# Window attention and a gated scan: residual kept by image columns, two gates in 64x64 tiles, results written by VectorE

**Trace summary.** The page is one execution under the profiler, slowest core; times in us unless marked ns, Lnnn a source line. Parts: engine busy times, 40 slices in busy tenths (PEclk is TensorE's granted clock), DMA queues, the critical chain, the costliest instruction groups (busy, mean ns, idle before and its releaser), DMA issues.

```text
span 355.7 us, 15764 instructions
## 1 busy us (share of the span) xinstructions
PE 322.4 (91%) x6970; PEld 208.1 (59%) x6970; DVE 261.9 (74%) x439; ACT 236.2 (66%) x445; POOL 131.5 (37%) x118
## 2 busy tenths in 40 slices
PE   4947889999999999999999999999976999996994
PEld 3733436766767676767667677677544344432563
DVE  0863258978978888788889898888567499998262
ACT  2336457667766685776677677767528699896393
POOL 2004254664456446544654664564124000000000
PEclk9986699999999999999999999999998799998999
DMA  8500000000000000000000000000000000000023
GB/s 223 193 0 2 0 5 5 4 4 4 4 5 5 4 5 4 6 2 6 5 4 5 4 4 4 6 4 4 4 3 2 0 1 0 0 2 0 29 89 118
DMA packets 9106, 6.77 MB, mean 19 GB/s; under 512 B 464, under 2 KB 8784, under 8 KB 9040
## 3 DMA queue, kind: packets, MB, share of 16 engines
q1 hardware_dynamic: 8768, 5.65, 5.2%
q10 hardware_dynamic: 272, 0.13, 0.1%
HBM read 3.68 MB, written 2.10 MB: 16 GB/s over the span
## 4 chain that ended last, share of the span: by engine, by line
PE 74%; DVE 13%; ACT 7%; issue 4%; DMA 1%; POOL 0%; SPq 0%; DVEq 0%
PE st_both L756 16%; DVE rden L595 9%; PE num_den L835 6%; PE bank L856 5%; PE num_den L846 5%; PE bank L866 5%; PE bank L936 4%; PE st_both L769 4%; PE bank L821 3%; PE bank L814 3%; PE s_both L708 3%; PE st_both L925 3%; PE s_both L740 2%; PE s_both L880 2%; PE s_both L944 2%
## 5 line engine op out<-in xcount | busy, mean ns | idle before, releaser
L300 POOL TENSOR_TENSOR arena<-kT,mat 128x512 bf16<-128x512 f32 x64 | 65.3, 1041 | 112.8 <-ACT kT L369 112.8
L350 ACT ACTIVATE arena<-st_both 128x1024 f32<-128x1024 f32 x64 | 65.6, 1024 | 60.5 <-PE st_both L769 60.1
L588 DVE TENSOR_REDUCE neg_max<-s_both 128x16 bf16<-128x1024 f32 x64 | 78.4, 1224 | 30.4 <-PE s_both L740 29.8
L756 PE MATMUL st_both<-arena,kT 32*64 32x256 f32 x1024 | 73.0, 395 | 3.1 <-ACT arena L350 2.5
L595 DVE RECIPROCAL rden<-num_den 128x128 f32<-128x128 f32 x64 | 60.8, 953 | 16.0 <-PE num_den L846 14.8
L304 POOL TENSOR_TENSOR arena<-qT,mat 128x1024 f32<-128x1024 f32 x32 | 60.6, 1894 | 0.0
L835 PE MATMUL num_den<-arena 128*32 128x64 f32 x2048 | 41.8, 221 | 3.6 <-issue 1.3
L756 PEld LDWEIGHTS st_both<-arena,kT 32*64 32x64 f32 x1024 | 33.0, 132 | 14.1 <-ACT arena L350 3.6
L846 PE MATMUL num_den<-arena,mat 128*32 128x128 f32 x1024 | 40.5, 276 | 0.2
L835 PEld LDWEIGHTS num_den<-arena 128*32 128x32 f32 x2048 | 34.4, 110 | 8.1 <-DVE rden L595 6.3
L369 ACT ACTIVATE kT<-bank,vec 64x256 f32<-64x256 f32 x64 | 30.1, 470 | 4.4 <-PE bank L857 2.8
(11 more groups left out here) (119 smaller groups left out, 500.2 us busy)
## 6 DMA issues: line engine op xcount, KB each, us to landing
gate<-x SPq DMA_DIRECT2D x8, 256.0 KB, 4.9
out<-o_sb SPq DMA_DIRECT2D x7, 256.0 KB, 2.3
mat<-mats SPq DMA_DIRECT2D x1, 739.0 KB, 6.0
th_raw<-bmats SPq DMA_DIRECT2D x1, 672.0 KB, 6.7
mat<-mats SPq DMA_DIRECT2D x1, 128.0 KB, 2.2
out<-o_sb SPq DMA_DIRECT2D x1, 128.0 KB, 1.9
out<-o_sb ACTq DMA_DIRECT2D x1, 128.0 KB, 2.3
vec<-vecs SPq DMA_DIRECT2D x1, 5.0 KB, 5.5
```

The costliest lines, as they stand in the source:

```text
L300: nc.gpsimd.tensor_tensor(kbd_v[l][:, :, half], by_head(kT[l])[:, :, half], head_only[:, :, half], ALU.mult).then_inc(k_bd[l], 1)
L350: act.activation(P_row[:, v], st_both[:], ACT.Exp).then_inc(exp_done[l], 1)
L588: nc.vector.tensor_reduce(neg_max[:, :, v * 2 * QH:(v + 1) * 2 * QH], s_both[:].rearrange("p s (c k) -> p s c k", k=WTOK), AX.X, ALU.max, ...
L756: mm(st_win[rows_of[i // 2], i % 2, par], kT[l][quad[i], at_w], qbd_v[l][quad[i], :, at_w], start=par == 0, stop=False)
```

**Starting point.**

| what | value |
|---|---|
| median of 3 runs | 356.57 us (355.04 to 358.34) |
| profiled execution, its own time | 358.53 us |
| its span | 355.7 us |
| TensorE busy | 322.4 us (91%) |
| VectorE busy | 261.9 us (74%) |
| ScalarE busy | 236.2 us (66%) |
| GpSimd busy | 131.5 us (37%) |
| mean of one silu or tanh of 128x512 | 0.69 to 0.70 us |
| mean of one residual copy by columns (L436) | 733 ns, x8 |
| mean of one result copy on ScalarE (L472) | 598 ns, x8 |

**Reference program.**

```python
def _gn(v, G=32, eps=1e-05):     # group norm over an image: 32 groups of 2 channels
    ...
def _L1_conv_ref(x, Wi, bi, Wl, bl, Wg, bg, Wo, bo, gamma, beta, lower_bound):
    ...
    lb = jnp.float32(lower_bound)
    inp = jax.nn.silu(x @ Wi + bi)
    gate = jax.nn.silu(x @ Wg + bg)
    lam = lb + (1.0 - lb) * jax.nn.sigmoid(x @ Wl + bl)
    inp = (1.0 - lam) * inp
    hiddens = _bidir(inp, lam, 0) + _bidir(inp, lam, 1)   # scans both ways, over images and over rows
    mu = jnp.mean(hiddens, axis=-1, keepdims=True)
    var = jnp.mean(jnp.square(hiddens - mu), axis=-1, keepdims=True)
    feat = (hiddens - mu) * jax.lax.rsqrt(var + 1e-05) * gamma + beta
    return feat * gate @ Wo + bo

x = x + _L0_conv_ref(_gn(x), ...)   # two passes of attention in 8x8 windows, 8 heads, the second shifted by 4
x = x + _L1_conv_ref(_gn(x), ...)
```

**Patch.** The residual `x2` and the normalized `xn2` are laid out by column (column, image, row) and no longer by image. A column is then contiguous, so the copy `x2_cols` on ScalarE goes, and the projection transposes `x2` itself; the output bias, which that copy added, is added by VectorE as it writes the result out of PSUM, which ScalarE did before. The first copy out of PSUM at the start is split in two. The recurrence gate (`wl`) and the input gate (`wi`) are made in 64x64 tiles, the input gate with its halves exchanged, and its silu is split in two to put them back. The result bank is bank 4 instead of 2, and bank 2 takes column 6, which is centred before the second variance. Products that nobody reads are put ahead of the transposes and of the last part of the second norm; those ahead of the gates stay. The table of matrices grows by 128 columns.

```diff
-        x2_v = x2[:].rearrange("p (g i e r) -> p g i r e", g=2, i=PAIRS, r=SIDE)
+        x2_v = x2[:].rearrange("p (e g i r) -> p g i r e", g=2, i=PAIRS, r=SIDE)
+        x2_img = x2[:].rearrange("p (k b r) -> p b k r", b=IMAGES, r=SIDE)
+        xn2_img = xn2.rearrange("p (k b r) -> p b k r", b=IMAGES, r=SIDE)
...
-        gate_ps, hc_ps = [b[:] for b in bank[0:4]], [bank[i][:] for i in (4, 5, 6, 7, 0, 1, 4, 5)]
-        out_ps, var_ps = gate_ps[2], gate_ps[3]
+        gate_ps, hc_ps = [b[:] for b in bank[0:4]], [bank[i][:] for i in (4, 5, 6, 7, 0, 1, 2, 5)]
+        out_ps, var_ps = hc_ps[0], gate_ps[3]
...
             def residual(step, slot):
                 act.wait_ge(xt_done, step + 1)
-                act.activation(x2_img.rearrange("p (g i) t -> p g i t", g=2)[:, :, bass.ds(step * 2, 2), :],
-                               bank[slot][:].rearrange("p (g i t) -> p g i t", g=2, i=2), ACT.Copy).then_inc(res_in, 1)
+                to = x2[:].rearrange("p (k g j) -> p g k j", k=COLS, g=2)[:, :, :, step * 2 * SIDE:(step + 1) * 2 * SIDE]
+                for g in range(2):
+                    act.activation(to[:, g], bank[slot][:, g * TOK:(g + 1) * TOK].rearrange("p (k j) -> p k j", k=COLS),
+                                   ACT.Copy).then_inc(res_in, 1)
...
-                act.activation(raw[k % SLOTS], gate_ps[(3 * k + 1) % 4], ACT.Silu, bias=V["bi"]).then_inc(lig_sb, 1)
+                act.activation(raw[k % SLOTS][0:64, :], gate_ps[(3 * k + 1) % 4][64:128, :], ACT.Silu,
+                               bias=V["bi"][0:64, :])
+                act.activation(raw[k % SLOTS][64:128, :], gate_ps[(3 * k + 1) % 4][0:64, :], ACT.Silu,
+                               bias=V["bi"][64:128, :]).then_inc(lig_sb, 1)
...
-            def residual_by_col(k):
-                act.activation(by_image(x2_cols[:, k * CTOK:(k + 1) * CTOK]), x2_by_col[:, :, k], ACT.Identity,
-                               bias=V["bout"]).then_inc(x2_cols_done, 1)
...
-            def results(k):
-                act.wait_ge(out_done, k + 1)
-                wait(act, stored[k % 2], DMA_INC * (k // 2))
-                act.activation(o_sb[k % 2][:], out_ps, ACT.Copy).then_inc(o_done, 1)
...
+            def results(k):
+                dve.wait_ge(out_done, k + 1)
+                wait(dve, stored[k % 2], DMA_INC * (k // 2))
+                nc.vector.tensor_tensor(o_sb[k % 2][:].rearrange("p (j c) -> p j c", j=BLOCKS),
+                                        out_ps.rearrange("p (j c) -> p j c", j=BLOCKS),
+                                        M["bout_rows"][:, None, :].broadcast_to([128, BLOCKS, 128]),
+                                        ALU.add).then_inc(o_done, 1)
...
             for k in range(1, COLS):
                 gated(k)
+                if k >= 2:
+                    results(k - 2)
+            results(COLS - 2)
+            results(COLS - 1)
...
+            for _ in range(2 * WARM_UP):
+                mm(bank[7][:, 0:TOK], M["ident"], mat[:, 0:TOK], start=True, stop=True)
...
+            warm_up(bank[6][:, 0:TOK])
             second_norm(bank[0], LAST, 17)
             warm_up(bank[6][:, 0:TOK])
...
             def gates(k):
-                for j, w in enumerate(("wl", "wi", "wg")):
-                    n = 3 * k + j
-                    wait(pe, lig_sb, n - 3)
-                    mm(by_image(gate_ps[n % 4]), M[w], xn2_by_col[:, :, k], start=True, stop=True).then_inc(lig_done, 1)
+                wait(pe, lig_sb, 3 * k - 2)
+                for rows, to_i in zip(rows_of, other_rows):
+                    mm(gate_ps[3 * k % 4][rows, :], M["wl"][rows, rows], xn2_col(k)[rows, :], start=True, stop=True)
+                    last = mm(gate_ps[(3 * k + 1) % 4][to_i, :], M["wi"][rows, rows], xn2_col(k)[rows, :],
+                              start=True, stop=True)
+                last.then_inc(lig_done, 2)
+                wait(pe, lig_sb, 3 * k - 1)
+                mm(gate_ps[(3 * k + 2) % 4], M["wg"], xn2_col(k), start=True, stop=True).then_inc(lig_done, 1)
...
             def centred(k):
-                if 4 <= k < 6:
+                if 4 <= k < 7:
                     wait(pe, lig_sb, 3 * COLS - 8 + k + 1)
-                elif k >= 6:
-                    wait(pe, normed_done, k - 5)
+                elif k == 7:
+                    wait(pe, normed_done, 2)
...
                 wait(pe, o_done, k)
-                wait(pe, x2_cols_done, k + 1)
...
-                    mm(out_ps[:, cs], x2_cols[:, at], M["ident"], start=True, stop=False, is_transpose=True)
+                    mm(out_ps[:, cs], x2[:, at], M["ident"], start=True, stop=False, is_transpose=True)
...
             variance(0)
+            centred(6)
             variance(1)
-            centred(6)
             variance(2)
             project(0)
             centred(7)
```

More of the change, by code:

```diff
@@ L52 @@
         ("wg", 128), ("wout", 128), ("head_rows", QH), ("den_cols", 2 * 32), ("of_pair", 2),
-        ("group_half", 64), ("group_both", 128), ("center", 128), ("mean", 128))
+        ("group_half", 64), ("group_both", 128), ("center", 128), ("mean", 128), ("bout_rows", 128))
 BMATS = (("ident_b", WTOK), ("shift_rows", NWIN * WTOK), ("region", NWIN * WTOK), ("other_region", NWIN * WTOK),
@@ L106, in conv_preact_kernel @@
         SCANS = 2 * IMAGES * LEN_R + 2 * SIDE * LEN_B
-        ARENA = SLOTS * SCANS + 2 * IMAGES * HALF_TOK
+        ARENA = SLOTS * SCANS + IMAGES * HALF_TOK
         FIRST = slice(0, PAIRS - 1)
@@ L127, in conv_preact_kernel @@
         fwd_b, bwd_b = ([part(SIDE * LEN_B) for _ in range(SLOTS)] for _ in range(2))
-        x2_cols = part(IMAGES * HALF_TOK)
         xn = {l: sb(f"xn{l}", [128, TOK]) for l in LAYERS}
@@ L178, in conv_preact_kernel @@
         stat2_done = sem("stat2_done")
-        biased, xn2_done, xn2_act, xn2_pool, x2_cols_done = (
-            sem(n) for n in ("biased", "xn2_done", "xn2_act", "xn2_pool", "x2_cols_done"))
+        biased, xn2_done, xn2_act, xn2_pool = (sem(n) for n in ("biased", "xn2_done", "xn2_act", "xn2_pool"))
         lig_done, lig_sb, lamr_sb, lamb_sb, inp_done, inpb_sb, scan_done = (
@@ L191, in conv_preact_kernel @@
         out_rows = out.rearrange("(j b) h (w t) c -> (b h) j w (t c)", j=BLOCKS, t=2)
-        x2_v = x2[:].rearrange("p (g i e r) -> p g i r e", g=2, i=PAIRS, r=SIDE)
-        x2_by_col = x2[:].rearrange("p (b k r) -> p b k r", k=COLS, r=SIDE)
-        x2_img = x2[:].rearrange("p (b t) -> p b t", t=HALF_TOK)
+        x2_v = x2[:].rearrange("p (e g i r) -> p g i r e", g=2, i=PAIRS, r=SIDE)
+        x2_img = x2[:].rearrange("p (k b r) -> p b k r", b=IMAGES, r=SIDE)
+        xn2_img = xn2.rearrange("p (k b r) -> p b k r", b=IMAGES, r=SIDE)
         x_win_v = x_win.rearrange("p (n t) -> p n t", t=TOK)
@@ L310, in _ @@
             for b in xn2_pool_images:
-                cs = slice(b * HALF_TOK, (b + 1) * HALF_TOK)
-                nc.gpsimd.tensor_scalar(xn2[:, cs], x2[:, cs], rstd2[:, b:b + 1], shift2[:, b:b + 1],
+                nc.gpsimd.tensor_scalar(xn2_img[:, b], x2_img[:, b], rstd2[:, b:b + 1], shift2[:, b:b + 1],
                                         ALU.mult, ALU.add).then_inc(xn2_pool, 1)
@@ L406, in _ @@
             for b in xn2_act_images:
-                cs = slice(b * HALF_TOK, (b + 1) * HALF_TOK)
-                act.activation(xn2[:, cs], x2[:, cs], ACT.Identity, bias=shift2[:, b:b + 1],
+                act.activation(xn2_img[:, b], x2_img[:, b], ACT.Identity, bias=shift2[:, b:b + 1],
                                scale=rstd2[:, b:b + 1]).then_inc(xn2_act, 1)
@@ L447, in _ @@
             gates_in(1)
-            act.wait_ge(y_out[2], PAIRS * 4)
             for k in range(2, COLS):
@@ L451, in _ @@
                 inputs_by_row(k - 1)
-                residual_by_col(k - 2)
             act.preload_act_table_set("natural_log_exp_and_others")
@@ L475, in _ @@
             squares(1)
-            for k in range(COLS - 2, COLS):
-                residual_by_col(k)
-            for t in range(1, COLS + 3):
+            for t in range(1, COLS + 1):
                 if 1 <= t <= COLS:
@@ L484, in _ @@
                     reciprocals(t - 1)
-                if t >= 3:
-                    results(t - 3)
             act.wait_ge(o_done, COLS)
@@ L506, in windows_in @@
                                       bank[2 + slot][:].rearrange("p (i t) -> p i t", i=2)).then_inc(win_in, 1)
-                dve.wait_ge(res_in, step + 1)
+                dve.wait_ge(res_in, 2 * step + 2)
                 for g in range(2):
@@ L510, in windows_in @@
                         b = step * 2 + i + g * PAIRS
-                        last = nc.vector.bn_stats(stats[:, bass.ds(b, 1), :], x2_img[:, bass.ds(b, 1), :])
+                        last = nc.vector.bn_stats(stats[:, b], x2_img[:, b])
                 last.then_inc(stat_done, 1)
@@ L550, in xn2_images @@
                 for b in images:
-                    cs = slice(b * HALF_TOK, (b + 1) * HALF_TOK)
```

(26 more changed lines are left out.)

**Outcome.** The kernel now needs 1.0% more time.

The changed kernel took 362.13 us (median of 4 runs, 359.66 to 362.89), the kernel before 357.45 us (355.04 to 358.88): a ratio of 1.0104, 95% interval 1.0064 to 1.0144, slower by 4.7 us. The profiled execution took 362.89 us, its span is 360.8 us.

A forecast was written before the change was run, and what follows sets the result against it. In the scans it took TensorE (busy all 10.00 us) and then VectorE (9.61) as bounds, in the tail the copy's handovers. Sum: -0.5 at the start, -4 ahead of the last centring, +4 after: 356.0 us, range 352.0 to 359.5.

The forecast's parts named there:

- its other side: Tail: gated product and copy overlap TensorE's work, 2.39 us per column stays, kernel takes 352 us; faster by over 1%: 0.25.
- The mechanism of the tail: After the last centring: copy behind the gated product on VectorE, projections wait for it; 3.05 us steps, six lose 4 us.
- the gain of 4 us ahead of the last centring: Gates, scans and column 6 centred under the last scans: the last centring starts about 4 us earlier.
- The gates: Gates before the scans: both ready about 2.5 us sooner, about 0.5 us left after two input-gate activations of about 0.7.
- The split silu in the scans: Input gate's two activations per column on ScalarE: their cost inside the scans counted as hidden.
- The scans: Scans: TensorE relieved of one product per column uncovers VectorE, roughly 0.3 us in each of five columns, 1.5 us.
- The early centring of column 6: End of scans: centring column 6 (4.47 us) runs under the last scans; some 2 us gained.
- The start: Transposes at the start: four unread products before the images land give an earlier fast clock, 0.5 us gained.
- The other rival of the prediction: Statistics and normalization: strided access also slows VectorE, and the kernel takes 359 us; no separate chance given.

**Why the prediction was wrong.**

The prediction was 356.0 us, no real change from the 356.57 us known then, in a range of 352.0 to 359.5. It set 4.5 us of gains (0.5 at the start, 4 ahead of the last centring) against 4 us lost after it. The last centring is TensorE's four accumulated products for column 7; the tail is what follows it. Measured were 362.13 us against 357.45 us, 1.04% slower and above the range.

**The main cause of the measured outcome** is that the result copy, which empties the PSUM bank of a projection, now stands in VectorE's queue behind the two normalizing products of the column two later. The next projection must wait for the copy, as both use that bank, and the second of the two products waits in turn for the projection before it to end, as it overwrites what that projection reads (a wait of 0.77 us at 342.25 us). Projection, product and copy so follow each other and do not overlap. With this order the time from the last centring to the last copy is 25.0 to 25.2 us in five traces, and 26.9 in a sixth where the clock fell to 0.62 in the tail; without it, it is 20.0 to 20.2 in four. Moved alone into the kernel before, the copy made that kernel 5.3 us slower (365.68 against 360.37 us). Taken back to ScalarE (without the output bias), or left on VectorE but put ahead of the two products, it made the changed kernel 1.2% faster than the kernel before (355.85 and 356.05 us against 360.37). That is near what the prediction gave as its other side, a tail that keeps its 2.39 us per column and gains 4.5 us in all.

**The mechanism of the tail was foreseen, its size was not: 4 us forecast, 5.2 measured.** The sum took one interval of 3.05 us, product, copy, handover and projection, six times. Four of the six intervals were 3.06 to 3.44 us and two, at the end, 2.39 and 2.40 us, where no products are left: together 17.4 us against 13.9 before, 3.5 us more. The missing 1.7 us are ahead of them. The copy of column 1 began 7.75 us after the last centring, 6.08 us before the change. Ahead of it stand the two products of column 3, which begin 6.22 us after the last centring in both kernels and hold the copy back for 1.53 us; the remaining 0.14 us lie between 6.08, where the copy began before, and 6.22. The sum began with the interval behind this first copy and left out the delay of the copy itself. In the one interval of 3.44 us the first product was late as well: it waited 1.23 us for the mean, logarithm and exponential of its column.

**The step that failed outright is the gain of 4 us ahead of the last centring:** 2 us from gates and scans, and some 2 us from centring column 6 early. In the two traces first compared, of the changed kernel and the kernel before, the gain was -0.2 us (56.2 us from the second norm before, 56.4 after). In two more traces of the changed kernel the stretch was 54.0 us, and 53.2 with the copy elsewhere and a clock of 1.00 throughout, so even at full clock 3.0 us were gained and not 4. Its parts:

- The gates: I forecast that both first gate products are ready 2.5 us sooner and 0.5 us are left once ScalarE has done the two halves of the silu. They were ready 2.7 us sooner after the second norm (1.2 us against 3.9). The first scan began 1.2 us sooner (4.21 us against 5.39), VectorE's input of column 1 0.2 us sooner (8.63 against 8.86). The split cost what was said: 0.69 us for 64x512, and 0.69 for 128x512 before.
- The split silu in the scans: its cost there was counted as hidden, at nothing. It was not hidden in column 1. VectorE waited 1.47 us for ScalarE's second input of that column, 0.39 before the change; the wait is 1.45 to 1.47 us in every trace of the changed kernel and of its variants, at full clock too. So 1.1 us were lost in a place where the sum had put nothing.
- The scans: I forecast 1.5 us, since TensorE would be relieved. It was relieved by 0.5 us per column (6.0 to 5.5 us), less than one product of 0.86: four tiles and the whole product behind them took 2.04 us in place of 1.72 for two whole ones. The Trainium skill, in TensorEngine Tiling (Array Packing), Key Properties, says that a change of tiling mode drains TensorE; the trace agrees in that each of the two groups takes about 0.1 to 0.2 us more than 0.86, though no run took the tiling away. The scans ended 1.5 us sooner where the clock stayed at 1.00 (50.9 us after the second norm, against 52.4), 0.7 us sooner in two traces of the changed kernel, and no sooner in the compared one. In the latter the clock went to 0.50 (1.2 GHz) from 284 to 288 us after TensorE had been idle for 2.62 us, the first centring took 4.39 us, not 3.43, and ScalarE waited 0.76 us for the next gates, a wait that is absent where the clock was 1.00.
- The early centring of column 6: the sum counted some 2 of its 4.47 us as gained. It began 3.2 us sooner (322.40 against 325.63 us) and, with the clock at 0.79 from 320 to 325 us, took 5.13 us. The mean of column 1 waited behind it, to 327.70 us in place of 324.09. ScalarE was idle for 4.56 us, the square of column 2 followed the logarithm, TensorE was idle for 1.26 us, and the last centring began where it had begun before. With column 6 centred late again the last centring began 1.2 us later than in the two traces of the changed kernel with full clock there, but at a clock of 0.66, which alone can account for that. What the early order is worth stays open. What is seen is that work moved ahead in an in-order queue also delays what stood there.

**The start** was forecast at 0.5 us gained and gave nothing. Products that nobody reads were put ahead of the first transposes; they ran for 3.78 us and ended 1.7 us after the transposes had begun in the kernel before. The transposes then ran at full speed from 9.26 us on, not from 10.76, and the attention began at 25.34 us against 25.03; in two more traces of the changed kernel it began at 24.8 and 25.0, in one more of the kernel before at 24.4.

The other rival of the prediction, that statistics and normalization with strides slow VectorE, has little in the trace: VectorE's busy time rose from 261.9 to 268.4 us, 5.5 of it the result copies, and the second norm ended no later (275.71 against 276.13 us).

What the change costs on average is less certain than the first ratio: 1.0104, 0.9952 and 1.0062, each with the kernel before beside it. The tail's 5.2 us are in all three traces, 2.2 us or more of gain ahead of it in two of them. Why the clock dips in one run and not in another, with the same program up to there, stays open. With unread products in the pauses it stood at 1.00 through the scans of one trace, but a dip came in its tail, and kernels with the same pause also ran without a dip.

**What to carry to other kernels.**

Before a PSUM copy is given to another engine, look at what stands ahead of it in that engine's queue and at what that work itself waits for; if the next product needs the bank, the copy goes first. Swapping the two gave back 5 us in the tail here (25.2 to 20.2 us), with the same instructions on the same engine. Work that is moved ahead in TensorE's queue can lose its gain again through the small product behind it, on which a chain of other engines hangs. An activation that is split in two takes its engine twice the time, and this shows wherever another engine waits for that one. And where TensorE's clock decides a few us, one trace of each kernel is not enough: compare stretches between events that both have.

**What the runs showed of the hardware.**

- An activation of 64x512 out of PSUM took 0.68 to 0.69 us, one of 128x512 0.69 us: half the partitions save nothing.
- A copy on VectorE of 128x512 out of PSUM with a second operand took 0.68 to 0.69 us, the plain one on ScalarE 0.60.
- The same instructions ran at a granted clock of 0.50 in one trace and 1.00 in another (284 to 288 us), after the same pause of TensorE of 2.6 us; from the second norm to the last centring this stretch of program took 53.2 to 56.4 us.
- Medians of the kernel before, measured four times, were 357.45, 360.37, 361.69 and 358.45 us, a spread of 1.2%, more than the effect in question.
